# Two layers of cross-attention and expert feed-forward: the attention pipeline of the second layer with its projection and second normalisation one step earlier

### What is the reference?

```python
def reference(x, ctx_1024, ...):
...
    def _L1_xattn_ref(query, key_value, Wq, bq, Wk, bk, Wv, bv, Wo, bo):
        ...
        scores = jnp.einsum('bhqd,bhkd->bhqk', Q, K) / np.sqrt(HEAD_DIM)
        causal = jnp.tril(jnp.ones((SQ, SKV), bool))
        scores = jnp.where(causal[None, None], scores, -jnp.inf)
        attn = jax.nn.softmax(scores, axis=-1)
        out = jnp.einsum('bhqk,bhkd->bhqd', attn, V)
        out = out.transpose(0, 2, 1, 3).reshape(B, SQ, D_MODEL)
        return out @ Wo.T + bo

    def _L1_ffn_ref(x, gate_w, bias, W1, W3, W2, sw1, sw3, sw2):
        ...
        logits = (X @ gate_w.T).astype(jnp.float32)
        scores = jax.nn.sigmoid(logits)
        _, idx = jax.lax.top_k(scores + bias[None, :], K)
        ...
        pos = jnp.take_along_axis(jnp.cumsum(onehot, axis=0) - 1, eid[:, None], axis=1)[:, 0]
        ...
    x = x + _L0_xattn_ref(_layernorm(x, axis=-1), ctx_1024, ...)
    x = x + _L0_ffn_ref(_layernorm(x, axis=-1), ...)
    x = x + _L1_xattn_ref(_layernorm(x, axis=-1), ctx_1024, ...)
    x = x + _L1_ffn_ref(_layernorm(x, axis=-1), ...)
    return x
```

### What does the change do?

The projection moves from places 5.5 and 6.4 to 4.1 and 5.2 of its step. The residual add and the whole second normalisation move from list 5 to the end of list 4, so into the step of the weighted sum; on ScalarE the root of this normalisation moves to 7.15 of list 4. Transposes and router logits go from the end of the next step to its beginning, the expert choice from list 6 to list 5, and only the counts and slots stay in list 6, at its beginning. The maxima of the second group (peaks(1)) are taken at the end of the step before instead of at the beginning of their own. The special places of the last steps are gone, and waits follow the new order.

```diff
--- before.py
+++ after.py
@@ -1443,7 +1443,7 @@
             def turn_x(t):
 
                 pe.wait_ge(S["xn_done"], (t.n + 1) * HALVES)
-                wait(pe, S["pf_done"], t.n - 4)
+                wait(pe, S["pf_done"], t.n - 3)
                 for s in range(HALVES):
                     for k in range(DC):
                         mm = pe.transpose(ps_w[:, k * SEQ + s * P:k * SEQ + (s + 1) * P], xn[t.p][:, s, k * P:(k + 1) * P], ident)
@@ -1518,7 +1518,7 @@
 
                 pe.wait_ge(S["recx_done"], t.n + 1)
                 wait(pe, S["ot_done"], t.n)
-                wait(pe, S["ex_done"], t.n - 1)
+                wait(pe, S["ex_done"], t.n)
                 for s in range(HALVES):
                     for c in range(DC):
                         mm = pe.transpose(ps_kv[:, c * SEQ + s * P:c * SEQ + (s + 1) * P],
@@ -1540,7 +1540,7 @@
 
             def turn_x3(t):
                 pe.wait_ge(S["xn3_done"], (t.n + 1) * HALVES)
-                wait(pe, S["ot_done"], min(t.n + 2, BATCH))
+                pe.wait_ge(S["ot_done"], t.n + 1)
                 wait(pe, S["ex_done"], t.n)
                 for s in range(HALVES):
                     for k in range(DC):
@@ -1559,7 +1559,7 @@
 
                 pe.wait_ge(S["any_done"], t.n + 1)
                 wait(pe, S["cnt_done"], t.n)
-                wait(pe, S["q_done"], min(t.n + 5, BATCH) * DC)
+                wait(pe, S["q_done"], min(t.n + 4, BATCH) * DC)
                 for s in range(HALVES):
                     pe.matmul(ps_small[:, s], tri_bf[:], hot_any[t.p][:, s, :], start=True, stop=False)
                     if s:
@@ -1569,13 +1569,12 @@
 
             unrolled(pe, [[],
                            [],
-                           [(1.3, turn_x), (3.5, queries(0)), (4.4, queries(1)), (4.45, value_bias), (6.3, scores(0))],
+                           [(1.3, turn_x), (3.5, queries(0)), (4.15, queries(1)), (4.16, value_bias), (6.3, scores(0))],
                            [(-0.1, scores(2)), (2.1, scores(4)), (4.2, scores(6))] + placed(turn, (1, 2, 3, 4, 5, 6, 7)),
-                           [(0, turn(NG - 1)), (1.2, attend(0)), (2.2, attend(1)), (3.3, inverse_sums), (5.5, project(0)),
-                            (6.4, project(1))],
-                           [(5.3, turn_x3), (7.1, gates)],
-                           [(5.6, prefix)]], BATCH,
-                     last={5.5: 3.7, 6.4: 3.8}, last_from=BATCH + 3)
+                           [(0, turn(NG - 1)), (1.2, attend(0)), (2.2, attend(1)), (2.3, inverse_sums), (4.1, project(0)),
+                            (5.2, project(1))],
+                           [(0.5, turn_x3), (1.25, gates)],
+                           [(0.3, prefix)]], BATCH)
 
         @block.scalar
         def _(act):
@@ -1654,9 +1653,8 @@
                             [(5.6, root1)],
                             [(2.2, turned), (5.05, queries(0)), (5.06, queries(1))],
                             placed(exps, range(8)) + placed(keep, (1.1, 2.1, 3.1, 4.1, 5.1, 6.1, 7.1)),
-                            [(0.1, keep(NG - 1)), (3.2, attended)],
-                            [(2.3, root3), (6.2, turned_x3)],
-                            [(0.5, gates)]], BATCH)
+                            [(0.1, keep(NG - 1)), (3.05, attended), (7.15, root3)],
+                            [(1.05, turned_x3), (2.05, gates)]], BATCH)
 
         @block.vector
         def _(ve):
@@ -1940,18 +1938,16 @@
                                         ALU.mult, ALU.add).then_inc(S["dest_done"], 1)
 
             unrolled(ve, [[],
-                           [(1.6, mix(0)), (2.6, mix(1)), (4.0, mix_done), (4.5, first_norm_var), (6.5, first_norm_a),
+                           [(1.6, mix(0)), (3.45, mix(1)), (4.0, mix_done), (4.5, first_norm_var), (6.5, first_norm_a),
                             (6.6, first_norm_b), (6.7, first_norm_c), (7.5, first_normed), (7.6, prepare)],
-                           [(7.45, peaks(0))],
-                           placed(lambda n: peaks(n + 1), (0, 1, 2, 3, 3.3, 4.3, 6)) + [(0.6, prepare_bias)],
-                           [(1.1, inverse), (1.2, inverse_spread), (3.4, attended)],
-                           [(0.2, add), (0.3, second_norm), (1.05, second_norm_var), (2.7, second_norm_a), (2.8, second_norm_b),
-                            (3.1, second_norm_c), (3.15, second_normed)],
-                           [(1.3, gates), (1.4, gate_score), (2.2, biased), (2.3, largest), (2.4, places), (2.5, experts),
+                           [(7.05, peaks(0)), (7.4, peaks(1))],
+                           placed(lambda n: peaks(n + 2), (1, 2, 3, 3.3, 4.3, 6)) + [(0.6, prepare_bias)],
+                           [(1.1, inverse), (1.2, inverse_spread), (3.4, attended), (6.15, add), (6.2, second_norm), (6.4, second_norm_var),
+                            (7.1, second_norm_a), (7.15, second_norm_b), (7.2, second_norm_c), (7.3, second_normed)],
+                           [(2.2, gates), (2.25, gate_score), (2.4, biased), (2.45, largest), (2.5, places), (2.55, experts),
                             (3.5, one_hot), (3.55, any_hot), (3.6, count_a), (3.65, count_b), (4.1, own_scores), (4.2, chosen),
-                            (5.1, chosen_sum), (5.2, sum_guard), (5.3, sum_inverse), (5.4, row_tail), (5.7, prefix), (5.8, own_prefix), (6.05, position),
-                            (6.1, past_end), (6.5, past_end_far), (6.6, slot)]], BATCH,
-                     last={1.1: 0.1, 1.2: 0.15, 2.7: 1.45, 2.8: 1.5, 3.1: 1.55, 3.15: 1.6, 3.4: 1.7}, last_from=BATCH + 3)
+                            (5.1, chosen_sum), (5.2, sum_guard), (5.3, sum_inverse), (5.4, row_tail)],
+                           [(0.35, prefix), (0.4, own_prefix), (0.5, position), (0.55, past_end), (0.9, past_end_far), (0.95, slot)]], BATCH)
 
 
 def phase_moe(nc, env):
```

### Where does the old version spend its time?

The page is one execution under the profiler, slowest core; times in us unless marked ns, Lnnn a source line. Parts: engine busy times, 40 slices in busy tenths (PEclk is TensorE's granted clock), DMA queues, the critical chain, the costliest instruction groups (busy, mean ns, idle before and its releaser), DMA issues. The chain is left out here.

```text
span 1041.6 us, 21028 instructions
## 1 busy us (share of the span) xinstructions
PE 863.2 (83%) x6053; PEld 716.6 (69%) x6054; DVE 777.9 (75%) x2570; ACT 560.1 (54%) x1927; POOL 340.9 (33%) x307
## 2 busy tenths in 40 slices
PE   4999999949999999998389999999999616988800
PEld 3787777748999999998256666666666416877700
DVE  5899998764688888886556999999997844665626
ACT  2343443226444333431289999999999405656500
POOL 0000000004022222100621265665745473778840
PEclk9999999969999999999689999999999857999955
DMA  7366655348343344420513243242321005988779
GB/s 240 122 200 220 210 194 183 128 158 251 117 134 105 133 142 138 136 89 26 129 41 60 66 126 92 67 93 68 69 66 44 23 15 134 201 162 142 114 173 351
DMA packets 132796, 134.36 MB, mean 129 GB/s; under 512 B 53943, under 2 KB 109224, under 8 KB 130520
## 3 DMA queue, kind: packets, MB, share of 16 engines
q1 hardware_dynamic: 107992, 102.96, 32.4%
q0 software_dynamic: 20352, 26.01, 12.7%
q10 hardware_dynamic: 4352, 4.20, 1.1%
HBM read 76.97 MB, written 61.60 MB: 133 GB/s over the span
## 5 line engine op out<-in xcount | busy, mean ns | idle before, releaser
L1620 ACT ACTIVATE h_pr<-h_ps_s,h_mx 128x120 f32<-128x120 f32 x512 | 180.5, 395 | 3.9 <-DVE h_mx L1795 3.9
L1418 POOL DMA_INDIRECT rows_d<-h_row,h_dest x128 | 128.4, 1003 | 121.6 <-DVE h_dest L1939 85.3
L1620 ACT ACTIVATION_READ_ACCUMULATOR h_pr<-h_ps_s,h_mx 128x1 f32 x512 | 124.1, 243 | 0.0
L2075 POOL DMA_INDIRECT sums_d<-m_yo,m_tok x64 | 100.2, 1565 | 40.2 <-ACT m_yo L2158 17.4
L901 POOL DMA_INDIRECT e_xg_all<-xn_d,e_tok_of x40 | 48.1, 1203 | 177.5 <-DVE e_y_all L1232 142.9
L1075 ACT ACTIVATE e_hid_all<-e_ps_f,e_b 128x616 f32<-128x616 f32 x64 | 49.6, 775 | 87.4 <-PE e_ps_f L968 44.3
L1494 PE MATMUL h_ps_p<-consts,h_pr 128*120 128x128 f32 x512 | 81.3, 282 | 18.5 <-ACT h_pt L1630 17.3
L983 PE MATMUL e_ps_y<-e_fc_hi,e_hid_hi 128*128 128x256 f32 (+1 forms) x320 | 92.2, 288 | 1.0 <-DVE e_fc_lo L1193 1.0
L1795 DVE TENSOR_REDUCE h_mx<-h_ps_s 128x4 f32<-128x480 f32 x128 | 82.8, 649 | 12.6 <-PE h_ps_s L1482 12.6
L983 PE MATMUL e_ps_y<-e_fc_lo,e_hid_hi 128*128 128x256 f32 (+1 forms) x320 | 89.2, 279 | 0.0
L983 PE MATMUL e_ps_y<-e_fc_hi,e_hid_lo 128*128 128x256 f32 (+1 forms) x320 | 89.1, 278 | 0.0
(11 more groups left out here) (283 smaller groups left out, 2367.0 us busy)
## 6 DMA issues: line engine op xcount, KB each, us to landing
e_fc<-in_fc_t SPq DMA_DIRECT2D x16, 1024.0 KB, 5.1
rows_d<-a_empty_rows SPq DMA_DIRECT2D x32, 272.0 KB, 2.8
sums_d<-a_zeros SPq DMA_DIRECT2D x34, 256.0 KB, 3.2
m_xr<-rows_d SPq DMA_DIRECT2D x32, 272.0 KB, 3.8
m_part<-sums_d SPq DMA_DIRECT2D x32, 256.0 KB, 6.1
y_d<-e_y_all SPq DMA_DIRECT2D x40, 128.0 KB, 1.7
a_x_in<-in_x SPq DMA_DIRECT2D x16, 256.0 KB, 3.1
a_xb<-in_x SPq DMA_DIRECT2D x16, 256.0 KB, 3.3
```

The costliest lines, as they stand in the source:

```text
L1418: pool.indirect_dma_start(rows_d, bass.IndirectOffsetOnAxis(ap=dest[t.n % 3][:, n:n + 1], axis=0), row[t.n % 3][:, n // TOP1, :], None, bo ...
L1620: act.activation(pr[n % 4][:, h, :], ps_s[n % 4][:, h * CTX:(h + 1) * CTX], ACT.Exp, bias=mx[n % 4][:, h:h + 1], accum_out=sums[t.p][:, s, ...
L2075: pool.indirect_dma_start(sums_d[t.p], bass.IndirectOffsetOnAxis(ap=tok[t.q][:, c:c + 1], axis=0), yo[t.q][:, c, :], None, compute_op=ALU. ...
```

### How long did it take before?

| | value |
|---|---|
| time, median of 3 | 1045.2 us (1040.29 to 1049.84) |
| profiled execution: time, span | 1043.74 us, 1041.6 us |
| busy over the span: PE, DVE, ACT, POOL | 83%, 75%, 54%, 33% |
| product that ends the attention of a batch (L1813), 16 times | starts at 546.9 us the first time, at 822.8 us the last |
| busy in 602.1 to 620.5 us: PE, DVE, ACT, POOL | 17.62, 16.96, 17.76, 11.52 us of 18.40 |
| busy in 840 to 850 us: PE, DVE, ACT, POOL | 0.32, 6.61, 0.00, 7.68 us of 10.00 |
| first load of the last phase issued | 864.24 us |

### What did the forecast say?

It took ScalarE, TensorE and VectorE to pace the middle together, so order within a step matters. 1045.2 + 16.5 (1.1 us in 15 steps) - 6.4 at the end gave about 1055.5; predicted 1056 us, range 1041 to 1066.

### Did it help?

Change in run time: +1.5%.

The changed kernel takes 1061.71 us (median of 3, 1059.61 to 1063.71) against 1045.2 us before: a ratio of 1.015, 95% interval 1.0106 to 1.0193. Slower, inside the range of the prediction. The profiled execution took 1061.71 us, its span is 1059.6 us (before 1041.6).

What follows compares the result with a forecast made beforehand.

Steps and rivals of the forecast that it cites:

- The stretch on TensorE: TensorE from second pair of scores to fifth turn: 3.0 us put in, against a 0.8 gap, 0.9 slack and 0.5 copy.
- The gap of 0.78 us: The old order's one gap on TensorE between the last exponentials and the fifth turn, counted against the work put in.
- the 0.9 us of slack: ScalarE's copy of the fifth turn started 0.9 us after that turn ended, counted as room against the added work.
- The size of the step: Each of 15 steps grows by 1.1 us, 0.8 from the loop and 0.3 for waits: +16.5 us.
- the counts and transposes: On TensorE ahead of the fifth turn: four transposes of the second normalised tile 0.5 us, counts 0.1 us.
- The 0.3 us of waits that had been allowed: Added per step for transposes waiting for a normalisation with a late root, and VectorE reaching the third maximum late.
- What follows the stretch in its loop: From the fifth turn to the last exponentials: ScalarE's copy of the transposed tile, about 0.5 us, leaves this part.
- The end: After the last slots 16 scatters queue instead of 24, ending near 855.0 instead of 861.45: -6.4 us.
- The rival: ScalarE stays the pace, its root fills idle time, steps fall to 17.9 us, time 1032 us; faster by over 1%: 0.16.

### Why was the prediction right in its direction and short in its size?

**The main cause.** The time rose because a step of the pipeline went from 18.74 to 20.19 us, and two parts of the change each do nearly that alone. One is on TensorE: half of the output projection (1.4 us with its bias) was put ahead of the second half of the queries, the last scores and the fifth turn of probabilities. With the projection moved alone, in the kernel before, the program took 1064.18 us, 1.0152 times the time before (1.0108 to 1.0197), as much as the whole change (1.015); the step became 19.93 us, and ScalarE waited 1.22 us in it for queries that TensorE had not computed. The other, as the traces read, is VectorE's new order: with this half of the projection put back in the changed kernel the step stayed at 20.09 us, and with VectorE relieved on top of that it fell to 19.66, the length of VectorE's own work. The two don't add up, as the longer loop sets the step.

**The stretch on TensorE: right in mechanism.** The prediction followed TensorE from the second pair of scores, which needs the last exponentials, to the fifth turn, and added what the change put there. The gap of 0.78 us ahead of the first turn went, as forecast, and the 0.9 us of slack behind the fifth turn became a wait of 0.76 us.

**The size of the step: the term that was mis-sized.** It forecast 1.1 us; the median step grew by 1.45. TensorE's stretch was to grow by 3.0 us of work put in, less the gap of 0.8, plus 0.3 allowed for waits: 2.5 us. It grew by 3.1 (12.7 to 15.8). It got two waits of 0.3 us, for the attention product ahead of the projection and for the transposed tile ahead of the router's matmuls; and the counts and transposes took 0.95 us from start to start (718.22 to 719.17), where 0.6 was forecast. The 0.3 us of waits that had been allowed were others, and the one for the normalisation, ahead of the transposes, didn't come. What follows the stretch in its loop, without the slack, was to become 0.5 us shorter and became 0.7 shorter (5.1 to 4.4). So 3.1 - 0.9 - 0.7 makes the 1.45, rounding aside. The forecast also took 18.4 us for the old step; that was an average into which the short last distance (13.8 us) had gone, and the usual one was 18.74.

**The last step: not foreseen.** The change dropped the special places of the last steps. The last distance between two attention products grew from 13.8 to 18.0 us. TensorE now does four transposes and the router's matmuls of the second last batch ahead of and between the last weighted sums. These rows are of the changed kernel, from the last turn on:

```profile
835.01 1.08 PE L1494 MATMUL h_ps_p<-consts,h_pr 128*120 128x128 f32 x4 [1.23 <-ACT h_pt L1629]
836.80 1.12 PE L1547 MATMUL h_ps_kv<-consts,h_row 128*128 128x128 f32 x4 [0.58 <-DVE h_row L1769]
839.72 1.92 PE L1554 MATMUL h_ps_kv<-h_gate_w,h_x_t 128*128 128x32 f32 x8
841.56 1.94 PE L1510 MATMUL h_ps_o<-h_pt,h_vm 120*32 120x256 f32 x16
```

And these of the kernel before:

```profile
817.25 0.62 PE L1494 MATMUL h_ps_p<-consts,h_pr 128*120 128x128 f32 x4 [0.86 <-ACT h_pt L1630]
818.56 3.57 PE L1510 MATMUL h_ps_o<-h_pt,h_vm 120*32 120x256 f32 x32 [0.69 <-ACT h_pt L1630]
```

From the start of the last turn to the last product it is 9.6 us instead of 5.6. The transposes and the router's matmuls make 2.9 of these 4 us from start to start. The wait of 0.58 us is no addition, as the sums waited 0.69 us there before. Most of the rest is the lower clock: the granted clock is 0.50 in the last 6 us ahead of this product (before 0.72), and the last turn takes 1.08 us instead of 0.62. A variant tells how much hangs on the clock: the projection was put back and VectorE's work interleaved, but TensorE's order from the last turn on is the same. Its granted clock stayed at 1.00 there, its router's matmuls took 1.08 us, and its last distance is 15.2 us. So some 1.4 us of the 4.2 came with the order at full clock, and the other 2.8 only where the clock was low; VectorE's order differs in that variant too, so the split is an estimate.

**The end: right to 0.3 us.** Forecast -6.4 us, since 16 instead of 24 scatters queue behind the last slots; from the last product to the last scatter it became 6.1 us shorter. Forecast in all: +16.5 - 6.4 = +10.1 us, which gives 1055.3 us (the prediction wrote 1055.5); measured on the trace to the last scatter -1.7 + 19.2 + 4.2 - 6.1 = +15.7 (the terms are rounded), and +16.5 by the medians.

**What undoing the projection showed.** If TensorE's stretch were all, putting the first half of the projection back behind the fifth turn in the changed kernel would have brought the old time back. It gave 1055.3 us, ratio 1.0095 (1.0061 to 1.013), with a usual step of 20.09 us, and ScalarE then waited about 1.0 us in most steps for VectorE's variance. Behind the loop over TensorE lies one over VectorE, 0.1 us shorter. As the trace reads, it is there because the second root now stands at the end of the step and VectorE's arithmetic waits for it (0.57 us in a step of the changed kernel), with everything behind. Relieving this loop as well (the seventh maximum earlier, the first root later) brought 19.66 us and 1052.46 us, ratio 1.0064 (1.0034 to 1.0095); there VectorE works almost without a pause. The prediction named VectorE only as a part of 0.3 us, so the second loop was not foreseen.

**The part of VectorE that remains.** VectorE had no room before either: from 640 to 700 us of the kernel before, the view of waits shows none of VectorE for another engine. Its instructions are the same, but its mean step less its recorded waits went from 18.8 to 19.7 us, since the new order joins operations that need each other. Joining such neighbours in the kernel before, nothing else, made the usual step 19.19 instead of 18.74 us (0.3 us by the mean); the time rose to 1049.99 us, ratio 1.0029 (0.9999 to 1.006), which by itself isn't beyond doubt. Separating them, on top of the relieved kernel of 1052.46 us, did not help (1056.77 us): the tile for the second transposes then came 1.26 us late for TensorE, and three steps of the profiled execution met a lower clock. So the mechanism is seen in the rows and in the step; how much of the 16.5 us it makes stays open.

**The rival.** The other side was to be that ScalarE stays the pace and a step falls to 17.9 us. No step of the middle fell, and in the changed kernel ScalarE is busy 18.29 us of 20, against 19.37 before: it waits more, so it isn't the pace.

### What carries over to other kernels?

In a pipeline where three engines are each some 90% busy, don't count on moving a part for free: look for the loop through it (which wait ends it, and how much room it leaves), and compare the work put in with that room. When one move is undone and the step stays, look for the next wait in the view: a second loop may be only a tenth of a microsecond shorter. And measure a step as the distance between two like instructions in the middle, since a mean over the whole stage takes in the short steps at its ends (here 18.4 us against 18.74).

### What did the hardware show beyond that?

VectorE's recorded lengths are not what an operation costs in a stream. An independent operation started 0.08 us before the recorded end of the one before it, one that needed its result 0.04 us after it. The Trainium skill (Perfetto Trace Analysis, section Optimizing Scalar/DVE Operations) gives an overhead for each instruction of about 60 ns for VectorE on SBUF, and says that the profiled latency is about twice this, since the half that acknowledges the write overlaps with the next instruction; the overlap of 0.08 us here is of that size. The Trainium skill's page VectorE: DVE Perf Modes (The DRAIN you can't avoid) says that after each operation the next one doesn't start until the pipeline is empty, that one which is not held starts earlier, and that in its own test a semaphore after each operation cost nothing extra. In these traces an operation that waits for its neighbour's result begins 0.12 us later than one that doesn't. So the traces agree that one with nothing to wait for starts earlier; for the semaphore they don't, and the measurement decides.

A lower TensorE clock can hide in such comparisons. In the changed kernel with its projection late, the granted clock fell for some microseconds in every third step of the profiled execution, and those steps took 21.27 instead of 20.09 us. TensorE was busy 13.56 us of the 15 from 685 to 700 us, the last of which already lie in such a fall (0.92 over the 15 us). With VectorE relieved as well no step of the middle showed one.
